# Lent gather rows get two homes, 11 more columns go to ACT and SP, and SP's stages are reordered

### Which function is being tuned?

```python
# r_x: (2048, 26, 8) int32, each in 0..124999; emb_table: (125000, 64) f32
pooled = emb_table[x].sum(axis=2)              # 8 rows of 256 B per field, 26 fields
feat = pooled.reshape(x.shape[0], -1)          # (2048, 1664)
for w1, b1, w2, b2 in three_blocks:            # hidden widths 1024, 1024, 512
    h = relu(feat @ w1 + b1)
    feat = relu(h @ w2 + b2 + feat)
return sigmoid(feat @ lin_w + lin_b)           # (2048, 1)
```

### What does the change do?

Each pass now spreads its lent columns over two homes with separate semaphores: in a wide pass unit 0's lent columns are those of chunk 7 (home 0) and unit 1's those of chunk 12 (home 1); the narrow pass uses home 0, the first half pass home 1 and the second half pass home 0. A wide pass lends 17 columns in place of 16 (ACT takes the extra one), the first half pass 5 in place of 2, the second 3 in place of 2: 11 more in all. A home is refilled as soon as its own chunk has been pooled. SP issues the rows of the narrow pass and of the first half pass in one stage, the weights of a stage go out between a fifth and three quarters (or 85%) of its rows in place of from the first row on, and the loads of `idx_b` and `idx_a` move to other places of SP's program. VectorE pools the first fills of the first half pass during the narrow pass's later matrices.

The diff, cut to its core:

```diff
-Kind = namedtuple("Kind", "units members lent")
-WIDE = Kind(2, 8, (4, 4))
-NARROW = Kind(1, 8, (4, 4))
-HALF = Kind(1, 4, (0, 2))
+Kind = namedtuple("Kind", "units members homes lent")
+WIDE = Kind(2, 8, ((0, 7), (1, 12)), ((4, 4), (4, 5)))
+NARROW = Kind(1, 8, ((0, 12),), ((4, 4),))
+HALVES = [Kind(1, 4, ((1, 12),), ((2, 3),)), Kind(1, 4, ((0, 12),), ((0, 3),))]
+HOMES = 2
...
+    return [(u, b, j) for u in range(kind.units) for b in range(kind.lent[u][f]) for j in range(QUARTERS)]
...
+    def home_of(kind, g, u):
+        home, chunk = kind.homes[u]
+        return home if g == chunk else None
...
+    def home_freed(p, home, f):
+        def place(kind):
+            return max(n for n, (g, u, h) in enumerate(fills(kind))
+                       if home_of(kind, g, u) == home and (h == f or kind in HALVES))
+        if not isinstance(p, int):
+            return fills_before(p) + (BASE - len(fills(WIDE)) + place(WIDE) + 1)
+        for q in reversed(range(p)):
+            if any(home == used for used, _ in KINDS[q].homes):
+                return BASE + fills_before(q) + place(KINDS[q]) + 1
+        return BASE
...
-    def fills_due(blocks):
-        return blocks * 19 // LATER
+    def fills_due(blocks, kind):
+        return blocks * 19 * samples_of(kind) // (samples_of(WIDE) * LATER)
...
+                    home = home_of(kind, g, u)
+                    if home is not None:
+                        fields = range(FPC) if kind in HALVES else (f,)
+                        pool.wait_ge(fills_pooled, home_freed(p, home, fields[-1]))
                         pool.sem_inc(fills_begun, 1)
-                        for h in range(FPC) if kind is HALF else (f,):
+                        for h in fields:
                             col = ((g - g0) * FPC + h) * kind.members
-                            for b in range(kind.lent[h], kind.members):
-                                column(shared[:, u, h, :], b, idx, u, col + b).then_inc(pool_landed[u][h], 16)
+                            for b in range(kind.lent[u][h], kind.members):
...
-                        if after is not None:
-                            due = fills_due(blocks)
-                            pool_fills(after, after_kind, done, due)
-                            done = due
+                        due = fills_due(blocks, kind)
+                        pool_fills(after, after_kind, done, due)
+                        done = due
...
-                    pool_fills(p, HALF, k, k + 1)
+                    pool_fills(p, KINDS[p], max(early, k), k + 1)
...
-            for p in range(WIDE_PASSES, PASSES):
-                fetch(p, KINDS[p])
-                finish(p - 1, KINDS[p - 1])
+            assert PASSES == WIDE_PASSES + 3
+            fetch(PASSES - 3, NARROW)
+            fetch(PASSES - 2, KINDS[-2])
+            finish(PASSES - 4, WIDE)
+            fetch(PASSES - 1, KINDS[-1])
+            finish(PASSES - 3, NARROW)
+            finish(PASSES - 2, KINDS[-2])
             help_last(PASSES - 1)
-            finish(PASSES - 1, HALF)
...
-            def stage(p, kind, after, before_it, over):
-                sp.wait_ge(fills_pooled, BASE + fills_before(p))
-                sp.sem_inc(sp_fetch_begun, 1)
+            def stage(p, kind, rows, before_it, first, last):
+                loads = [(q, of, n, load) for q, of in rows for n, load in enumerate(loads_of(of, 0))]
                 parts = (WSLOTS if before_it is None else PIECE_COUNT) * PARTS
-                loads = loads_of(kind, 0)
                 steps = len(loads) * 2
                 loaded = 0
                             next_part(before_it, part // PARTS, part % PARTS)
                     return due
-                for n, (u, b, j) in enumerate(loads):
-                    at = rows_at(SP_ENGINE, 0, p, n)
+                def load_second_half():
+                    sp.wait_ge(fills_pooled, fills_before(p) + BASE)
+                    load_idx(p, kind, 1)
+                for step, (q, of, n, (u, b, j)) in enumerate(loads):
+                    home, _ = of.homes[u]
+                    if (b, j) == (0, 0):
+                        if u == 1 and before_it is not None:
+                            load_second_half()
+                        sp.wait_ge(fills_pooled, home_freed(q, home, 0))
+                        sp.sem_inc(sp_fetch_begun, 1)
+                    at = rows_at(SP_ENGINE, 0, q, n)
                     for s in range(LOADED):
-                        sp.dma_start(lent_home(u, 0, b, j * LOADED + s), row_of(at[s])
-                                     ).then_inc(sp_landed[u][j], 16)
+                        sp.dma_start(lent_home(home, 0, b, j * LOADED + s), row_of(at[s])
+                                     ).then_inc(sp_landed[home][j], 16)
                         if s % (LOADED // 2) == LOADED // 2 - 1:
-                            step = 2 * n + s // (LOADED // 2) + 1
-                            loaded = load_due(min(parts, int(parts * step / (over * steps))))
-                    if n == len(loads) * 3 // 4 and after is not None:
-                        sp.wait_ge(fills_pooled, fills_before(p) + (BASE + IDX_HALF * len(fills(kind)) // CHUNKS))
-                        load_idx(after, kind_after(p), 0)
+                            share = (2 * step + s // (LOADED // 2) + 1) / steps
+                            loaded = load_due(max(loaded, min(parts, int((share - first) / (last - first) * parts))))
+                    if kind is NARROW and (q, n) == (p, len(loads_of(of, 0)) - 1):
+                        load_second_half()
+                if not loads:
+                    load_second_half()
                 loaded = load_due(parts)
-                if after is not None:
-                    if not loads:
-                        sp.wait_ge(fills_pooled, fills_before(p) + (BASE + IDX_HALF * len(fills(kind)) // CHUNKS))
-                        load_idx(after, kind_after(p), 0)
-                    sp.wait_ge(fills_pooled, fills_before(p) + (BASE + len(fills(kind))))
-                    load_idx(after, kind_after(p), 1)
-            def kind_after(p):
-                return KINDS[p + 1] if isinstance(p, int) else WIDE
+                if not (isinstance(p, int) and p == PASSES - 1):
+                    sp.wait_ge(fills_pooled, fills_before(p) + (BASE + IDX_HALF * len(fills(kind)) // CHUNKS))
+                    load_idx(p + 1, KINDS[p + 1] if isinstance(p, int) else WIDE, 0)
             load_idx(0, WIDE, 0)
             load_idx(0, WIDE, 1)
             sp.wait_ge(lent_at_ready, FPC)
-            stage(0, WIDE, 1, None, 0.75)
+            stage(0, WIDE, [(0, WIDE)], None, 0, 0.75)
             sp.wait_ge(lent_at_ready, 2 * FPC)
-            with sp.Fori(1, WIDE_PASSES - 1) as p:
-                stage(p, WIDE, p + 1, p - 1, 0.75)
-            stage(WIDE_PASSES - 1, WIDE, WIDE_PASSES, WIDE_PASSES - 2, 0.75)
-            stage(WIDE_PASSES, NARROW, WIDE_PASSES + 1, WIDE_PASSES - 1, 1)
+            with sp.Fori(1, WIDE_PASSES) as p:
+                stage(p, WIDE, [(p, WIDE)], p - 1, 0.2, 0.75)
+            assert PASSES == WIDE_PASSES + 3
+            stage(PASSES - 3, NARROW, [(PASSES - 3, NARROW), (PASSES - 2, KINDS[-2])], PASSES - 4, 0.2, 0.85)
             for p in range(HALF0, PASSES):
-                stage(p, HALF, p + 1 if p + 1 < PASSES else None, p - 1, 1)
+                stage(p, KINDS[p], [], p - 1, 0, 1)
```

More of the change, by code:

```diff
@@ L25, in passes_of @@
 def passes_of(batch):
[L27 removed]
+    last = [NARROW] + HALVES
     wide = batch - sum(samples_of(kind) for kind in last)
@@ L59, in build_rec @@
     WIDE_PASSES = KINDS.count(WIDE)
-    HALF0 = KINDS.index(HALF)
-    assert KINDS[:WIDE_PASSES] == [WIDE] * WIDE_PASSES and KINDS[HALF0:] == [HALF] * 2
+    HALF0 = KINDS.index(HALVES[0])
+    assert KINDS[:WIDE_PASSES] == [WIDE] * WIDE_PASSES and KINDS[HALF0:] == HALVES
     WSLOTS = 4
@@ L64, in build_rec @@
     IDX_HALF = 7
-    LAST = CHUNKS - 1
     OWN = FIELDS - FPC
     SLOTS = 12
-    LOADS = max(len(loads_of(kind, f)) for kind in KINDS for f in range(FPC))
+    LOADS = [max(len(loads_of(kind, f)) for kind in KINDS) for f in range(FPC)]
     ROW_BYTES = DIM * 4
@@ L111, in fills, with in_slots @@
         return [(g, u, f) for g in range(CHUNKS) for u in range(kind.units)
-                for f in ((0,) if kind is HALF else range(FPC))]
-    def in_homes(kind):
-        return sum(g == LAST for g, _, _ in fills(kind))
+                for f in ((0,) if kind in HALVES else range(FPC))]
+    def home_of(kind, g, u):
+        home, chunk = kind.homes[u]
+        return home if g == chunk else None
+    def in_slots(kind):
+        return [n for n, (g, u, _) in enumerate(fills(kind)) if home_of(kind, g, u) is None]
     def fills_before(p):
@@ L120, in rows_before, with landed_by, kept, lent @@
     def rows_before(p):
[L121 to L136, removed]
+        return before(p, lambda kind: len(in_slots(kind)) // SLOTS * BAG * 16)
+    def landed_by(p, of, home, f):
```

(104 more changed lines are left out.)

29 lines of the change are left out of this document (15 added, 14 removed).

### What does the profiler show before the change?

The page is one execution under the profiler, slowest core; times in us unless marked ns, Lnnn a source line. Parts: engine busy times, 40 slices in busy tenths (PEclk is TensorE's granted clock), DMA queues, the critical chain, the costliest instruction groups (busy, mean ns, idle before and its releaser), DMA issues.

```text
span 4073.6 us, 60466 instructions
## 1 busy us (share of the span) xinstructions
PE 2154.4 (53%) x10076; PEld 1746.0 (43%) x10076; DVE 836.2 (21%) x1471; ACT 24.4 (1%) x57; POOL 3023.9 (74%) x3210
## 2 busy tenths in 40 slices
PE   0021296613956139651496415954169531697987
PEld 0021185412854128531384304843058421585954
DVE  0011121201212012120221212212122121222342
ACT  0000000000000000000000000000000000000001
POOL 7777777777777777777777777777777777777772
PEclk9965698755987569775698757977579775898988
DMA  2332153431534325343253422435234352446896
GB/s 66 68 70 45 29 146 96 126 81 29 154 92 125 79 45 147 88 136 64 53 146 88 139 54 67 136 89 141 46 78 131 92 147 30 123 131 195 304 355 250
DMA packets 281808, 456.23 MB, mean 112 GB/s; under 512 B 95574, under 2 KB 128998, under 8 KB 281382
## 3 DMA queue, kind: packets, MB, share of 16 engines
q1 hardware_dynamic: 162112, 344.52, 27.4%
q0 software_dynamic: 102528, 105.19, 11.8%
q10 hardware_dynamic: 16742, 2.26, 1.9%
HBM read 451.66 MB, written 0.01 MB: 111 GB/s over the span
## 4 chain that ended last, share of the span: by engine, by line
POOL 48%; issue 19%; SPq 18%; PE 10%; DMA 4%; DVE 1%; POOLq 0%; ACT 0%; DVEq 0%
POOL rows L302 45%; SPq L851 14%; PE sums L682 5%; SPq L279 3%; POOL shared L302 2%; DMA weights<-in_w 2%; PE sums L541 2%; SPq L810 1%; PE first_sum L526 1%; PE first_sum L541 1%; DMA shared<-in_emb_table,idx_b 1%; DMA rows<-in_emb_table,idx_b 0%; DVE pooled L365 0%; DMA rows<-in_emb_table,idx_a 0%; PE turned L505 0%
## 5 line engine op out<-in xcount | busy, mean ns | idle before, releaser
L302 POOL DMA_INDIRECT rows<-in_emb_table,idx_a x1792 | 1691.0, 944 | 552.9 <-issue 546.7
L302 POOL DMA_INDIRECT rows<-in_emb_table,idx_b x1280 | 1207.6, 943 | 390.7 <-issue 388.8
L682 PE MATMUL sums<-hidden,weights 128*128 128x256 f32 (+1 forms) x4160 | 907.3, 378 | 185.9 <-DMA weights<-in_w 183.0
L682 PEld LDWEIGHTS sums<-hidden,weights 128*128 128x128 f32 x4160 | 767.5, 196 | 327.4 <-issue 222.2
L509 PE MATMUL turned<-ident,pooled 128*128 128x128 f32 x195 | 51.9, 360 | 1248.6 <-DVE pooled L365 1224.1
L365 DVE TENSOR_REDUCE pooled<-rows 128x64 f32<-128x512 f32 x360 | 363.3, 1017 | 1418.2 <-DMA rows<-in_emb_table,idx_b 1152.5
L526 PE MATMUL first_sum<-feat,weights 128*128 128x256 f32 (+1 forms) x1664 | 469.1, 449 | 301.3 <-DVE feat L378 221.2
L682 PE MATMUL sums<-feat,weights 128*128 128x256 f32 (+1 forms) x2496 | 535.1, 378 | 134.1 <-DMA weights<-in_w 134.1
L509 PEld LDWEIGHTS turned<-ident,pooled 128*128 128x128 f32 x195 | 27.9, 172 | 1272.0 <-DVE pooled L365 1240.1
L682 PEld LDWEIGHTS sums<-feat,weights 128*128 128x128 f32 x2496 | 466.3, 197 | 201.5 <-issue 138.7
L526 PEld LDWEIGHTS first_sum<-feat,weights 128*128 128x128 f32 x1664 | 376.5, 243 | 375.0 <-issue 120.1
(11 more groups left out here) (49 smaller groups left out, 269.9 us busy)
## 6 DMA issues: line engine op xcount, KB each, us to landing
shared<-in_emb_table ACTq DMA_DIRECT2D x8192, 0.2 KB
shared<-in_emb_table SPq DMA_DIRECT2D x7680, 0.2 KB
weights<-in_w SPq DMA_DIRECT2D x140, 768.0 KB
weights<-in_w SPq DMA_DIRECT2D x70, 1024.0 KB
weights<-in_w SPq DMA_DIRECT2D x80, 896.0 KB
weights<-in_w SPq DMA_DIRECT2D x100, 384.0 KB
rows<-in_emb_table,idx_a POOLq DMA_INDIRECT x1792
weights<-in_w SPq DMA_DIRECT2D x50, 512.0 KB
```

What stands on the lines that cost most here:

```text
L302: return pool.indirect_dma_start(out=to[:, at * DIM:(at + 1) * DIM], out_offset=None, in_=table, in_offset=bass.IndirectOffsetOnAxis(ap=id ...
L682: last = nc.tensor.matmul(sums[:, bank, 0:N], block_of(j, k, m), inputs[:, k, 0:N], start=(k == 0), stop=(k == ROWS[i] - 1))
```

### What were the times without the change?

| | us |
|---|---|
| median of 3 runs | 4075.46 (4075.3 to 4078.33) |
| profiled execution, its own time | 4075.47 |
| its span in the profile | 4073.6 |
| POOL busy | 3023.9 (74%) |
| TensorE matmul busy | 2154.4 (53%) |
| VectorE busy | 836.2 (21%) |
| share of 16 DMA engines, weights' and lent rows' queue | 27.4% |

### Faster or slower?

Run time went up by 1.1%.

The changed kernel takes 4119.34 us (median of 4 runs, 4118.68 to 4123.92) against 4076.89 us: ratio 1.0108, 95% interval 1.0095 to 1.012. It is 42 us slower, outside the forecast range.

The account below looks back on a forecast made before the run. The prediction took POOL to bound the kernel: 21 to 23 us of stalls for two late index loads against 13.7 us saved by eleven fewer columns, net about +8, so 4083 us, range 4059 to 4091.

Parts of the forecast that it names:

- POOL bounds the kernel, and 11 columns are worth 13.7 us: POOL's columns, 1.249 us each: eleven fewer save 8.7 us by the wide passes' end and 5.0 in the half passes.
- SP is held at its second weight piece until the last wide pass's first matrix is done, near 3504.5: SP's merged stage: the second weight piece, due after 6.5 of 24 row loads, waits until about 3504.5 us.
- The second index load of the narrow pass is issued near 3647 and costs 18 us: idx_b, behind 9.5 row loads of 15 us, lands near 3650; POOL wants it at 3632, a stall of 18 us.
- The first index load of the half pass costs 3 us more: Pass 8's idx_a, behind all 24 row loads, goes out at 3760, lands near 3763; POOL is ready at 3760.
- The strongest way to the other side: SP gets past pass 6's weight waits some 20 us sooner, neither index load is late, 13.7 us remain saved: 4062 us.

### Why was the prediction wrong?

The main cause of the 42 us: GpSimd (POOL), which bounds the kernel, stood 41.6 us for the narrow pass's second index load and 24.5 us for the first half pass's first one, because the change had put both behind row loads and weights in SyncE's (SP's) program. 66.1 us of waits stand against 13.7 us saved by 11 fewer columns. The forecast had both waits, but at 18 and 3 us: behind the second weight piece it put at nothing the time that SP stands for pieces still in use (21.5 and 23.6 us ahead of the two loads), and it let a load land in 3 us, where POOL followed after 11. With all index loads moved forward POOL never stood; that alone brought 4106.5 us, since ScalarE (ACT) is a second bound 13 us behind the first. With ACT's extra column in the wide passes given back as well it was 4069.6 us.

- **POOL bounds the kernel, and 11 columns are worth 13.7 us: right.** POOL's instructions fell from 3210 to 3199. The narrow pass's first column came at 3491.91 in place of 3500.72 (8.8 us, forecast 8.7), and the tail behind POOL's last column stayed (66.1 us before, 66.5 after). That POOL never waited before was not quite so: one wait of 3.8 us for VectorE in the half passes went away too.
- **SP is held at its second weight piece until the last wide pass's first matrix is done, near 3504.5: right.** It was let go at 3505.0.
- **The second index load of the narrow pass is issued near 3647 and costs 18 us: the mechanism was right, the size wrong.** POOL was ready at 3631.8, as forecast (3632). The load went out at 3661.6. The estimate took its 15.0 us for a row load with three weight parts from a stretch of the kernel before in which SP stood 0.2 us for weight pieces; here SP stood four times, 21.5 us in all, between 3505 and this load (without that a row load took 14.2 us). And it was followed by POOL 11.4 us after its issue, not 3. 18 + 14.6 + 8.4 gives 41.
- **The first index load of the half pass costs 3 us more: the mechanism was right, the size wrong, and a loop was missed.** It went out at 3796 and not at 3760. VectorE pools the narrow pass's fills between evictions of the last wide pass, in one order. It stood 41.7 us for a fill that POOL could not yet gather; TensorE stood 32.5 us for VectorE's eviction; the weight piece that TensorE had not finished held SP for 23.6 us; and behind that came the load for which POOL then stood. A late load so delays the next one. With VectorE held to the 14 fills that need no late index, this load went out 17.9 us sooner, but it landed 16.2 us after its issue, and POOL's wait for it fell from 24.5 to 12.5 us: the loop is shown. What breaking it there is worth is not settled: 10.0 us between the profiled executions, 2.4 us between the medians (4116.94 against 4119.34), with runs that spread over 7 us.
- **What the prediction did not look at: ACT.** Nine columns of 128 rows in a wide pass are 1152 single-row DMAs. ACT took 472 us to issue them, 0.41 us a row with the register loads, and 27 to 31 us more until it went on. From one pass's first row to the next's that makes 496 to 503 us, and POOL's pass of 399 columns at 1.249 us is 498 us. With eight columns it took about 425 us and could run ahead. Without slack ACT ended the rows of the narrow and half passes at 4002 to 4005 us, and the narrow pass's probabilities came only behind them. VectorE's copy of the half pass's logits waits for those, and all fills of the last pass wait behind that copy. With every index load early, the extra column in the wide passes cost 37 us (4106.5 against 4069.6), although it took seven columns from POOL.
- **"The strongest way to the other side", 4062 us with no index load late, was out of reach for this change.** With no index load late it took 4106.5 us; only without the 17th column did it come to 4069.6, which is 7 us faster than before (ratio 0.9983, 0.9973 to 0.9993), about what the four columns of the half passes (5.0 us) and POOL's vanished wait there (3.5 us beyond a usual gap) are worth.

Neither cause alone explains the loss: giving back ACT's column alone left 4110.4 us, moving the index loads alone 4106.5. With the column given back, POOL's two waits fell from 66.1 to 44.8 us together. Of these 21.3 us, 13.7 are that POOL followed the two loads sooner after their issue (6.2 and 2.7 us in place of 11.4 and 11.2). ACT fetched rows at both moments in the changed kernel; with the column given back it fetched none at the first and had only just begun at the second. So ACT's extra rows may have a part in the index waits too; no run here isolates it.

The Trainium skill, page "Perfetto Trace Analysis", section "What 'DMA-bound' means", names an issuing engine whose sequencer track is solid with DMA slices as a bound of its own; the trace agrees, with ACT's row DMAs filling 470 to 473 of 496 to 503 us in each wide pass. The Trainium skill, page "DMA: Bandwidth & Descriptors", section "Issuing engines are not separate DMA queues", says that the sequencer's time to initiate a DMA "is usually small relative to the DMA itself"; for 256-byte rows this trace differs: a row took 0.41 us of ACT's time and some 0.17 us of the DMA engines' (an estimate: the packets of ACT's queue took 2.4% of the time of 16 engines over 4122 us, for 9344 rows). A column of 128 such rows costs ACT 52 us, where it costs POOL 1.249 us.

### What carries over to other kernels?

When work is handed to a helper engine, sum that engine's own time per period against the bound engine's, with everything else in its program: here 472 + 28 us against 498 left no slack, and with no index load late a saving of 1.25 us a pass became a loss of 37 us. When an engine's program is reordered, list every small load in it that somebody waits for, and place each by when it is needed. Behind an engine that waits in order, one late load delays the next, so mending one wait alone may only uncover the next one: follow the waits of the bound engine until none is left before judging the idea.

### What was not expected of the hardware?

Small loads landed late, and not only behind large ones. In the kernel before, the index loads of 96 KB show 2.1 us from issue to landing. In the runs with lent columns in two homes:

- Behind 48 weight parts, with ACT fetching rows, a load of 28 KB was followed by POOL 13.8 us after its issue (3893.05, 3906.85; both index loads moved forward).
- Right behind two weight parts, a load of 48 KB was followed 11.4 us after its issue with ACT fetching rows (3661.62, 3673.02; the changed kernel) and 6.2 us with ACT fetching none (3671.00, 3677.15; the 17th column given back alone).
- With no weight part issued in the 43 us ahead of it, a load of 28 KB was followed 11.2 us after its issue with ACT fetching rows (3796.00, 3807.16; the changed kernel), landed after 16.2 us in the same case with VectorE held to 14 fills (3778.14), and after 1.9 us where ACT had begun 0.4 us before (3792.00; the 17th column given back alone).

Both weight parts ahead in SP's queue and ACT's single-row DMAs beside it go with a late landing; no run separates them cleanly. The Trainium skill, page "DMA: Bandwidth & Descriptors", section "Queues, rings and completion order", says that each DMA engine takes the descriptors of one issuing engine's ring in order; the trace agrees where weight parts stood ahead, with 13.8 us behind 48 of them, but that order does not account for the 11.2 and 16.2 us with none.

TensorE's clock made the late start dearer. In the kernel with every index load moved forward and the 17th column kept, TensorE was idle for 28 us before VectorE, which stood for ACT's probabilities, was let go; the granted clock was 0.50 (1.2 of 2.4 GHz) when it started, and the first fills followed each other 2.9 us apart, at 4030 us, with the clock at 0.74 on average from 4028 to 4035, 1.7. With 16 columns the fills came 2.9 us apart too, at 0.50 between 3975 and 3990 us, but there POOL was still gathering the last of them. Windows of the kernel with 17 (us, PE busy, granted clock, DMA share, GB/s):

```profile
3990.00:4005.00 15.00, 0.00 (x0) 0.50 1.00 391
4005.00:4020.00 15.00, 11.27 (x44) 0.50 0.02 8
4020.00:4035.00 15.00, 10.91 (x50) 0.61 0.39 140
4035.00:4050.00 15.00, 14.06 (x90) 0.82 0.47 165
```
